# Two source tiles in one count column: 16-bit counts whose bytes are read as fp8, and natural node tiles in the second net of a graph kernel

### What is the reference?

```python
edge_index = jnp.stack([src, dst])
h = jnp.maximum(_layernorm(x), 0.0)
# first net: encoder, 5 gated layers, decoder
h = relu(h @ enc_w1.T + enc_b1) @ enc_w2.T + enc_b2
for w in conv_w:                                   # 5 layers
    m = h @ w
    agg = segment_sum(m[src], dst, n_nodes)
    gi, gh = agg @ gru_wih.T + gru_bih, h @ gru_whh.T + gru_bhh
    r, z = sigmoid(ir + hr), sigmoid(iz + hz)
    h = (1 - z) * tanh(i_n + r * h_n) + z * h
x = x + sigmoid(relu(relu(h) @ dec_w1.T + dec_b1) @ dec_w2.T + dec_b2)
# second net: normalized adjacency with self loops, rows and columns exchanged
h = jnp.maximum(_layernorm(x), 0.0)
v = dinv[row] * dinv[col]                          # dinv = degree ** -0.5
h = relu(segment_sum(v * h[col], row) @ W1.T + b1)
x = x + (segment_sum(v * h[col], row) @ W2.T + b2)
```

### What was edited?

A count column now stands for two source tiles, 2g and 2g+1. The narrow one-hot is 13 x 5 = 65 wide, and its nonzero value is 1 for an even source tile and 256 for an odd one. The count that comes out is written to AT as a 16-bit number, so that its low byte is the count of the even tile and its high byte that of the odd one. These bytes are read as fp8, where byte n has the value n/64; scales of 64 (`UNIT`) make up for it. The narrow one-hot is the product of two smaller tables, made once for 128 windows. In CT the transposed 16-bit pairs now belong to two source tiles, so the nodes of the second net are in natural tiles; the packing of the last pair (`VP`, `ZP`, `CTL`) goes, and self loops are added as integers.

```diff
-        AT3 = AT[:, 0:T * DP].rearrange("p (t d) -> p t d", t=T)
+        AT16 = AT[:, 0:2 * NG * DP].bitcast(U16).rearrange("p (g d) -> p g d", g=NG)
+        AT8 = AT[:, 0:2 * NG * DP].rearrange("p (g d r) -> p g d r", g=NG, r=2)
+        sources = lambda t, n0, w, k=P: AT8[0:k, t // 2, n0:n0 + w, t % 2]
...
+            def factors(w0, w1):
+                a, z = w0 % PW // 2, (w1 - 1) % PW // 2 + 1
+                n_ = z - a
+                for hot, m, v in ((pair_hot, NG, gT), (node_hot, W, dT)):
+                    keys_of = v[:, w0:w1].rearrange("p (a b) -> p a b", b=2)
+                    last = nc.vector.tensor_tensor(hot[:, a:z], iotaP[:, 0:m, :].unsqueeze(1).to_broadcast([SL, n_, m, 2]),
+                                                   keys_of.unsqueeze(2).to_broadcast([SL, n_, m, 2]), ALU.is_equal)
+                link(last)
+                weights = wT[:, w0:w1].rearrange("p (a b) -> p a b", b=2)
+                link(nc.vector.tensor_tensor(node_weight[:, a:z], node_hot[:, a:z],
+                                             weights.unsqueeze(2).to_broadcast([SL, n_, W, 2]), ALU.mult))
             def onehots(b):
...
-                for oh, io, v, n_ in ((ohP[b % BL], iotaP, pT, 128), (ohK[b % BL], iotaK, kT, W * T)):
-                    pairs = v[:, b * J:(b + 1) * J].rearrange("p (a b) -> p a b", b=2)
-                    last = nc.vector.tensor_tensor(oh, io.unsqueeze(1).to_broadcast([SL, GW, n_, 2]),
-                                                   pairs.unsqueeze(2).to_broadcast([SL, GW, n_, 2]), ALU.is_equal)
-                last.then_inc(onehots_ready, 1)
+                pairs = pT[:, w0:w0 + J].rearrange("p (a b) -> p a b", b=2)
+                nc.vector.tensor_tensor(ohP[b % BL], iotaP.unsqueeze(1).to_broadcast([SL, GW, 128, 2]),
+                                        pairs.unsqueeze(2).to_broadcast([SL, GW, 128, 2]), ALU.is_equal)
+                a = w0 % PW // 2
+                nc.vector.tensor_tensor(ohK[b % BL].rearrange("p a (g d) r -> p a g d r", g=NG),
+                                        pair_hot[:, a:a + GW].unsqueeze(3).to_broadcast([SL, GW, NG, W, 2]),
+                                        node_weight[:, a:a + GW].unsqueeze(2).to_broadcast([SL, GW, NG, W, 2]),
+                                        ALU.mult).then_inc(onehots_ready, 1)
...
-                for h, v in enumerate((pf, kf)):
-                    last = nc.tensor.transpose(PS[EC2][0:SL, h * PW:(h + 1) * PW], v[:, k, :], ident[0:PW, 0:PW])
+                for h, v in enumerate((pf, kf, gf, rf)):
+                    last = nc.tensor.transpose(PS[EC2][0:SL, h * PW:(h + 1) * PW], v[:, k % 2, :], ident[0:PW, 0:PW])
...
-                        last = nc.tensor.matmul(PS[2 + 2 * g + w // 4][:, (w % 4) * 128:(w % 4) * 128 + W * T],
+                        last = nc.tensor.matmul(PS[2 + 2 * g + w // 4][:, (w % 4) * 128:(w % 4) * 128 + CW],
...
-                        last = nc.tensor.matmul(bank[:, 0:w], H16[:, l % 2, t, h, :], AT3[:, t, n0:n0 + w],
+                        last = nc.tensor.matmul(bank[:, 0:w], H16[:, l % 2, t, h, :], sources(t, n0, w),
...
-                        AT3[0:P, :, w0 * W:(w0 + gw) * W].rearrange("p t (w d) -> p t w d", w=gw),
-                        counts[:, 0:gw, 0:W * T].rearrange("p w (t d) -> p t w d", t=T),
-                        ACT.Copy, saturate=False).then_inc(window_bank_free, 1)
+                        AT16[0:P, :, w0 * W:(w0 + gw) * W].rearrange("p g (w d) -> p g w d", w=gw),
+                        counts[:, 0:gw, 0:CW].rearrange("p w (g d) -> p g w d", g=NG),
+                        ACT.Copy).then_inc(window_bank_free, 1)
...
-                nc.scalar.activation(pkT[:, :, k * PW:(k + 1) * PW],
-                                     PS[EC2][0:SL, 0:2 * PW].rearrange("p (h w) -> p h w", h=2), ACT.Copy
-                                     ).then_inc(keys_copied, 1)
+                nc.scalar.activation(pkT[:, 0:3, k * PW:(k + 1) * PW],
+                                     PS[EC2][0:SL, 0:3 * PW].rearrange("p (h w) -> p h w", h=3), ACT.Copy)
+                nc.scalar.activation(wT[:, k * PW:(k + 1) * PW], PS[EC2][0:SL, 3 * PW:4 * PW], ACT.Copy,
+                                     bias=1.0, scale=255.0).then_inc(keys_copied, 1)
...
-            sp.wait_ge(packs_cleared, 2)
-            sp.wait_ge(input2_lo, NC)
-            packed(VP, V16, input2_packed)
-            sp.wait_ge(projected_lo, NC)
-            packed(ZP, Z16, projected_packed)
...
-            pe.wait_ge(input2_packed, 64)
-            pe.wait_ge(last_pairs_packed, 4 * NC)
-            last_pairs_sum(SUM1[0], 0, VP, sum1_ready)
+            pe.wait_ge(input2_tail, 1)
+            pe.wait_ge(last_rows_doubled, 1)
+            last_tile_sum(SUM1[0], 0, sum1_ready)
```

More of the change, by code:

```diff
@@ L28, in gnn_kernel @@
     TL = 2 * NG
[L29 to L32, removed]
+    SW = FG * P + 64
+    assert LR <= 64 and FG * 2 == FT and NG * 2 == T + 1
+    UNIT = 64.0
     W = 5
@@ L43, in gnn_kernel @@
     assert NR * RL == E
-    SL = 128
+    SL = 127
     NS = NR // GP
@@ L61, in gnn_kernel @@
     width = lambda c: min(TC * P, N - TC * P * c)
-    CU = [(TC * c, min(TC, TL - TC * c)) for c in range(NC)]
-    parts = lambda c: [(CU[c][0], CU[c][1], P)] if rows2(CU[c][0]) == P else [
-        (u, 1, rows2(u)) for u in range(CU[c][0], CU[c][0] + CU[c][1])]
+    parts = lambda c: [(CH[c][0], CH[c][1], rows(CH[c][0]))]
     NORMS = [(c, c + 1) for c in range(NC)]
@@ L91, in carve @@
             return v
-        AT = sb("AT", [128, T * DP + 256 * NG - DP], FP8)
-        CT = sb("CT", [128, NG * SC * 2], FP8)
+        AT = sb("AT", [128, 2 * ((NG - 1) * DP + T * P)], FP8)
+        CT = sb("CT", [128, T * SW * 2], FP8)
         HT = sb("HT", [128, N], F32)
         H16 = sb("H16", [128, 2, TL, 2, F], F16)
-        AT3 = AT[:, 0:T * DP].rearrange("p (t d) -> p t d", t=T)
[L98 to L101, removed]
+        AT16 = AT[:, 0:2 * NG * DP].bitcast(U16).rearrange("p (g d) -> p g d", g=NG)
+        AT8 = AT[:, 0:2 * NG * DP].rearrange("p (g d r) -> p g d r", g=NG, r=2)
+        sources = lambda t, n0, w, k=P: AT8[0:k, t // 2, n0:n0 + w, t % 2]
+        CT8 = CT[:, :].rearrange("p (k s) -> p k s", k=T)
+        CT16 = CT[:, :].bitcast(U16).rearrange("p (k s) -> p k s", k=T)
+        CTP = CT[:, :].bitcast(BF16).rearrange("p (k s) -> p k s", k=T)
+        columns_of = lambda k, u, n=P: CT8[:, k, 2 * P * (u // 2) + u % 2:2 * P * (u // 2) + u % 2 + 2 * n - 1:2]
+        CTU = CT[:, :].bitcast(U8)
+        STEP = 2 * (2 * SW + P)
+        own = lambda r, g0, g1: CTU[:, r * (2 * SW + 1) + g0 * STEP:r * (2 * SW + 1) + g1 * STEP].rearrange(
+            "p (g x) -> p g x", x=STEP)[:, :, 0:2 * P - 1:2]
+        own_at = lambda t, n: CTU[0:n, t * 2 * SW + (t // 2) * 2 * P + t % 2:t * 2 * SW + (t // 2) * 2 * P + t % 2 + 2 * n - 1:2]
+        assert NG * 2 - 1 == T and T * GP == N
+        junk = lambda k: CT8[0:k, :, 2 * P * (FG - 1):2 * P * (FG - 1) + GP]
         tail16 = H16[:, 0, TL - 1, 0, :]
-        VP = sb("VP", [128, F], F16)
-        ZP = sb("ZP", [128, F], F16)
         ident = sb("ident", [128, 128], F32)
@@ L169, in gnn_kernel @@
         idx = early([PW, KW], I32)
+        lanes = early([128, 128], F32)
         Gt = early([PW, KW, 2 * SL], I32).rearrange("p k (s h) -> p k s h", h=2)
[L171 to L177, removed]
+        tf = early([PW, 2, SL], F32)
+        pf = early([PW, 2, SL], F32)
+        kf = early([PW, 2, SL], F32)
+        uf = early([PW, 2, SL], F32)
+        gf = early([PW, 2, SL], F32)
+        rf = early([PW, 2, SL], F32)
+        pkT = early([SL, 4, KW * PW], BF16)
+        pT, dT, gT, wT = [pkT[:, h, :] for h in range(4)]
         iotaP = early([SL, 128, 2], BF16)
-        iotaK = yS[:, 0:W * T].bitcast(BF16).rearrange("p (n r) -> p n r", r=2)
         ohP = [early([SL, GW, 128, 2], BF16) for _ in range(BL)]
-        ohK = [early([SL, GW, W * T, 2], BF16) for _ in range(BL)]
+        ohK = [early([SL, GW, CW, 2], BF16) for _ in range(BL)]
+        pair_hot = early([SL, PW // 2, NG, 2], BF16)
+        node_hot = early([SL, PW // 2, W, 2], BF16)
+        node_weight = early([SL, PW // 2, W, 2], BF16)
         enc1 = early([128, F], F32)
@@ L214, in gnn_kernel @@
         EARLY_TILES = 2 * TC
[L215 to L216 removed]
+        OUT = late([P, T, F], F32)
+        dinvO = late([P, T], F32)
         V16 = H16[:, 0, :, :, :]
[L218 to L219 removed]
+        Z16 = late([P, T, 2 * F], F16).rearrange("p t (h f) -> p t h f", h=2)
+        assert p2[0] <= 2 * NG * DP
         gp = [0, 0]
@@ L240, in gnn_kernel @@
         gb2 = spare(1, [128, 1], F32)
-        assert gp[0] <= T * DP and gp[1] <= NG * SC * 2
+        assert gp[0] <= 2 * NG * DP and gp[1] <= T * SW * 2
         AGG, RB, ZB, NB, IB, TB, CB = (0, 1), 2, 3, 4, 5, 6, 7
@@ L590, in _, with columns @@
                 for p0, p1 in ((0, LR // 16 * 16), (LR // 16 * 16, LR)):
[L591 to L601, removed]
```

(168 more changed lines are left out.)

152 lines of the change are left out of this document (59 added, 93 removed).

### Where does the old version spend its time?

How to read it: one execution, slowest core, us unless ns; L and a number is a source line. 1 busy time by engine, 2 the same in 40 slices (tenths; PEclk the granted TensorE clock), 3 DMA queues, 4 the chain that set the end, 5 groups by cost and what they waited for, 6 DMA issues and landing times.

```text
span 733.4 us, 9912 instructions
## 1 busy us (share of the span) xinstructions
PE 719.4 (98%) x4071; PEld 394.7 (54%) x4071; DVE 330.1 (45%) x662; ACT 318.0 (43%) x471; POOL 43.1 (6%) x57
## 2 busy tenths in 40 slices
PE   6999999999999999999999999999999999999998
PEld 4556666445444454444444444544445545558887
DVE  7999997625032241123231222655644642122532
ACT  5988776736244344244443334432446422122000
POOL 4230000000000000000000000120002220000000
PEclk9999999999999999999999999999999999999999
DMA  6020000825003232022230212520001100000100
GB/s 169 3 92 10 3 4 3 163 55 90 2 6 63 56 54 39 1 49 42 48 77 0 49 38 38 94 87 2 1 0 61 46 1 1 1 1 3 38 25 32
DMA packets 79240, 28.41 MB, mean 39 GB/s; under 512 B 70519, under 2 KB 78390, under 8 KB 79062
## 3 DMA queue, kind: packets, MB, share of 16 engines
q1 hardware_dynamic: 78230, 26.93, 17.3%
q0 software_dynamic: 240, 0.66, 0.3%
q10 hardware_dynamic: 720, 0.13, 0.1%
HBM read 8.03 MB, written 2.60 MB: 14 GB/s over the span
## 4 chain that ended last, share of the span: by engine, by line
PE 87%; DVE 7%; DMA 2%; ACT 1%; POOL 1%; SPq 1%; issue 1%; DVEq 0%; ACTq 0%
PE PSA L1266 37%; PE PSA L1488 9%; PE PSA L1352 7%; PE PSA L1432 5%; PE PSA L1208 4%; PE PSA L1279 4%; PE PSA L1288 4%; PE PSA L1283 4%; PE PSA L1287 4%; PE PSA L1281 4%; PE PSA L1290 4%; DVE CT L880 3%; PE PSA L1420 2%; PE PSA L1408 1%; DVE stat L842 1%; ACT HT L1585 1%
## 5 line engine op out<-in xcount | busy, mean ns | idle before, releaser
L1266 PE MATMUL PSA<-AT,H 128*128 128x512 fp8e3 (+1 forms) x1470 | 275.4, 347 | 0.0
L1266 PEld LDWEIGHTS PSA<-AT,H 128*128 128x128 f16 x1470 | 126.8, 98 | 150.7 <-issue 12.0
L1093 DVE SCALAR_TENSOR_TENSOR rS<-PSA,bias,rS 128x512 f32<-128x512 f32 (+1 forms) x35 | 23.9, 682 | 260.7 <-ACT rS L1671 260.7
L1671 ACT ACTIVATE rS<-PSA,bias 128x512 f32<-128x512 f32 (+1 forms) x35 | 22.1, 632 | 184.6 <-PE PSA L1287 184.5
L1594 ACT ACTIVATE AT<-PSA 128x1000 fp8e3<-128x1000 f32 (+1 forms) x79 | 74.5, 999 | 16.8 <-PE PSA L1208 16.6
L1568 ACT ACTIVATE CTL<-AT 128x3125 fp8e3<-128x3125 fp8e3 (+1 forms) x25 | 69.9, 2797 | 0.0
L1432 PE MATMUL PSA<-CT,H 128*128 128x512 fp8e3 (+1 forms) x336 | 65.3, 351 | 0.1
L1488 PE MATMUL PSA<-AT,CT 128*128 128x256 f16 x576 | 64.9, 273 | 0.0
L1488 PEld LDWEIGHTS PSA<-AT,CT 128*128 128x128 fp8e3 x576 | 55.5, 98 | 6.5 <-issue 0.2
L1352 PE MATMUL PSA<-AT,H 128*128 128x512 fp8e3 x245 | 58.0, 379 | 0.0
L880 DVE TENSOR_TENSOR CT<-CT 128x2048 bf16<-128x2048 bf16 x40 | 48.6, 1216 | 0.0
(11 more groups left out here) (186 smaller groups left out, 662.3 us busy)
## 6 DMA issues: line engine op xcount, KB each, us to landing
AT<-scale_scratch SPq DMA_DIRECT2D x1, 1562.5 KB, 6.3
H<-in_x SPq DMA_DIRECT2D x1, 1536.0 KB
out<-AT SPq DMA_DIRECT2D x12, 128.0 KB
comb_scratch<-CT SPq DMA_DIRECT2D x1, 960.0 KB, 4.7
comb<-comb_scratch SPq DMA_DIRECT2D x5, 192.0 KB
H<-yS SPq DMA_TRANSPOSE x48, 2.5
H<-in_x SPq DMA_DIRECT2D x1, 512.0 KB
CT<-AT SPq DMA_TRANSPOSE x25, 4.0
```

Of the source, the lines that this page charges most:

```text
L1266: last = nc.tensor.matmul(bank[:, 0:w], H16[:, l % 2, t, h, :], AT3[:, t, n0:n0 + w], start=(t == 0 and h == 0), stop=(t == T - 1))
```

### How fast was the old version?

| | |
|---|---|
| time, median of 3 runs | 735.04 us |
| the profiled execution | span 733.4 us, beside times of 735.04 to 735.43 us |
| TensorE (PE) busy | 719.4 us, 98% |
| weight loads (PEld) busy | 394.7 us, 54% |
| VectorE (DVE) busy | 330.1 us, 45% |
| ScalarE (ACT) busy | 318.0 us, 43% |
| chain that ended last | PE 87%, DVE 7%, DMA 2%, ACT 1%, POOL 1% |

### Did it help?

The kernel now needs 1.3% less time.

The changed kernel takes 726.14 us (median of four runs, 725.58 to 726.16) against 735.23 us before (735.04 to 735.53). The ratio is 0.9874, 95% interval 0.986 to 0.9888: 9.1 us less. The profiled executions have spans of 723.4 and 733.4 us, which is 10.0 us apart. About half of the additional 0.9 us comes from the profiled execution being the lowest of the four: the other three have spans of 723.9 to 724.0 us. The rest lies outside the spans, as the time exceeds the span by 2.2 us in the changed kernel and by 1.8 us in the one before. What follows places the 10.0 us.

The account below looks back on a forecast made before the run. VectorE and TensorE were held full in the window-counting stage, with VectorE setting it after the change. Stage gain 11 us (VectorE's net 12, less 1 for a longer start) plus 2 us for packing: 735.0 - 11 - 2 = 722 us, range 713 to 733.

Parts of the forecast that it names:

- both had to be relieved: Window-counting stage, about 17 to 123 us: VectorE and TensorE both full; of savings 12 and 18 us the smaller counts.
- VectorE sets the changed stage: Window-counting stage: TensorE's 18 us saving exceeds VectorE's 12 us, so VectorE sets the stage; stage gain 11 us.
- VectorE's net saving: VectorE in the window-counting stage: 23 us less one-hot work, minus added tables and key steps, net about 12 us.
- The narrow one-hot: VectorE, each of 40 blocks: 2000 to 1040 elements, 1191 to about 620 ns, 0.57 us less per block, 23 us in all.
- The factor tables: Added VectorE work: about 2,900 elements per 128 windows, some 1.8 us five times, or 9 us.
- The longer keys: Added VectorE work in the window-counting stage: longer key steps cost 1 to 2 us.
- The later start: Start of the window-counting stage: four key transposes, a second copy and factors cost about 1 us.
- TensorE's share: TensorE window products: 59 ns falls to about 30 ns at 65 columns, 0.46 us per block, 18 us in all.
- the strided fp8 reads are free: TensorE aggregations: reading fp8 at a stride of two bytes costs nothing, as in the second net already.
- the packing transfer's 2 us: Second net: the 1.82 us packing transfer on the chain goes, with its issue, winning about 2 us.
- The way to a slower kernel: VectorE's narrow one-hot: product of doubly broadcast factors takes 1.2 us, time about 744 us; chance of slower 0.10.

### Why was the prediction right in its direction and too large?

The kernel became 9.1 us faster; 13 us were forecast, with a time of 722 us and a range of 713 to 733 us. The main cause of the measured gain is the stage in which the edges are counted into the adjacency, window by window: it brought 7.8 of the 10.0 us between the two profiled executions. There TensorE (625 window products between aggregation pieces) and VectorE (two one-hots per 16 windows) were both full, and the change relieved both.

**That both had to be relieved was right.** The prediction held the stage to be shared, and took the smaller of two savings. With window products of 125 columns again and VectorE relieved, the kernel took 735.10 us, as before the change. With the narrow products kept and VectorE loaded as before by an additional compare in each block, it took 732.56 us. The changed kernel takes 726.14 us. The 2.2 us won behind the stage are in all three times. So neither half alone ends the stage more than 1.3 us earlier, and the pair ends it 7.8 us earlier. Both kernels with one half keep the later start of the one-hots (by 1.6 and 1.7 us); without it the halves would be worth 0.2 and 3.0 us at most, still far from the pair. ScalarE, which lost 44 us of busy time, showed no part: with 15.4 us of it put back by a second activation behind each eviction of counts the kernel took 726.00 us, and TensorE waited for no eviction in the stage.

**That VectorE sets the changed stage was right.** The chain runs on it up to 101 us. Adding one small compare per block lengthened its work by 4.3 us and the kernel by 3.5 us; a larger one gave 7.5 and 6.4 us. With about 8 us of table-making taken off it the kernel took 721.68 us, 4.5 us less, and the chain was TensorE's from 47 us on.

**The step that failed is VectorE's net saving: 12 us were forecast, 7.8 us came.** From the start of its first one-hot to the operation behind its last, VectorE took 108.3 us before (11.22 to 119.55 us) and 100.6 us after (12.60 to 113.16 us). The terms, forecast and measured:

- The narrow one-hot was put at 620 ns, in proportion to 1040 of 2000 elements. It took 692 ns. The compares and products of one-hots and tables lie on one line whatever their form: 80 elements 0.19 us, 640 0.49 us, 1040 0.69 us, 1664 1.02 us, 2000 1.19 us, 2048 1.22 us, which is about 0.15 us + 0.52 ns per element. From one start to the next the narrow one-hot took 1.11 us before and 0.61 us after: 0.50 us per block and 20 us in all, not 23 us.
- The factor tables were put at 9 us, from their elements alone. Their lengths add up to 10.5 us, in eighteen operations that each pay the fixed part. Counted from start to start, 9.7 us of them lie between the first one-hot and the last, and the rest is in the later start.
- The longer keys were forecast at 1 to 2 us. They take 1.12 us in place of 0.86 us for 128 windows, 1.1 us in the four rounds behind the first one-hot.
- VectorE's pauses were not in the sum. They add up to 2.1 us after and 0.7 us before, 1.3 us more. The longest, 0.9 us in all, are waits for GpSimd.

20 - 9.7 - 1.1 - 1.3 = 7.9 us, close to the 7.8 us seen.

**The step from there to the stage missed a term too.** The later start was forecast at 1 us and was 1.4 us, so VectorE was through with the one-hots 6.4 us earlier (at 113.16 in place of 119.55 us). That the stage ended 7.8 us earlier is TensorE's part. It reached its last window 3.9 us later than that before (123.40 us) and 2.4 us after (115.59 us): 1.4 us less, taken from the unrounded times. The forecast had nothing for this, and it is chance that it cancels the later start.

**TensorE's share was nearly right.** 30 ns were forecast for a window and 34 ns measured (0.54 us for 16, before 0.95 us), which gives 0.41 us per block and 16 us in all, not 18 us. This is more than VectorE's saving, so it was not the smaller of the two.

**That the strided fp8 reads are free was right**: 10.57 us for 49 products, before 10.58 us.

**That the packing transfer's 2 us would be won was wrong, though about as much was won elsewhere.** The chain of the kernel before named the packing transfer as the last thing TensorE waited for, but TensorE had products of its own until 0.2 us before its end. With four such transfers and the wait for them put back into the changed kernel, it took 726.11 us. That 2 us were forecast behind the stage and 2.2 us came is luck. What the second net gained, 1.6 us, stands in small pieces of the two chains. The projection of a chunk (the product with the second net's second weights) takes 1.78 us in place of 1.88 us, and the one of the last node tiles has half as many products:

```profile
630.10 1.78 PE PSA L1425 x16
...
660.90 0.57 PE PSA L1425 x4
```

Before they were these:

```profile
639.23 1.88 PE PSA L1420 x16
...
670.41 0.99 PE PSA L1420 x8
```

Seven such pieces give 6 x 0.1 + 0.4 = 1.0 us; another 0.5 us came between the fifth layer and the second net's first product with its weights, 0.2 us of which can be the wait for the packing. That these pieces are shorter because their stationary operand is now contiguous was not tried. The layers' 0.6 us is mostly one small step: the degree scales had to be reordered for even and odd nodes and now are only transposed, which went from 0.57 to 0.11 us in the chain.

**The way to a slower kernel did not come true.** It was feared that a product of two doubly broadcast operands runs at half the compare's rate. The narrow one-hot, which is such a product, took 692 ns and lies on the line of the compares, so the time of about 744 us that hung on it was never near.

### What carries over to other kernels?

Where two engines are both full, price a change on each by itself and take the smaller saving as the first estimate. Putting back one side alone misleads: here the wide windows took back 9.0 us and VectorE's load 6.4 us, as if each were nearly the whole gain. Scale an operation with its elements only after taking off its fixed part, got from two rows of different size, and count distances between starts and not lengths. A transfer that the chain names is worth only the gap that it leaves on the engine that waits, and the timeline shows that gap.

### What did the runs show of the hardware?

VectorE's operations overlap: one of 0.19 us is followed after 0.11 us, one of 0.69 us after 0.61 us and one of 1.22 us after 1.13 us. So of the fixed 0.15 us about half is a cost when operations stand in a row. The Trainium skill says so (Perfetto Trace Analysis, Optimizing Scalar/DVE Operations): about 60 ns per VectorE operation on SBUF, with a profiled latency of about twice that, as the second half overlaps with the next instruction. These runs agree, with some 0.07 us.

VectorE's busy share does not show what relieving it is worth. It was 19.96 of 20 us in the kernel before in the stretch from 80 to 100 us, and yet taking about 8 us off VectorE alone, with the wide windows kept, did not shorten the stage: VectorE's pauses between its first one-hot and its last grew to 6.7 us instead.

A weight load with its product of 65 columns took 34 ns, with weights that are every other element of their row; with 53 columns and contiguous weights it took 25 ns. The Trainium skill says that full weight loads of 128 columns in types other than fp32 take the fast path, packed or strided (TensorE: Matmul & The Clock Gate, Weight-path perf modes). The trace agrees in so far as a strided load and its product together took no more than 34 ns. TensorE's granted clock was 1.00 in these stretches of the changed kernel, the 2.4 GHz level.
